# The low part of the q/k split taken on GpSimd instead of VectorE

### Which function is being tuned?

```python
xn = layernorm(x)
# left branch: one attention + mixture-of-experts layer
h = rmsnorm(xn, attn_norm_w)
q, k, v = h @ w_q, h @ w_k, h @ w_v          # 16 query heads, 4 key/value heads of 16
q, k = rope(q), rope(k)
attn = softmax(causal(q @ k.T / 4))
y = xn + (attn @ v) @ w_o
hm = rmsnorm(y, moe_norm_w)
s = y + top2_of_8_experts(hm)                # silu(hm @ w1) * (hm @ w3) @ w2
# right branch: gated FFN, inner width 704
g = silu((silu(xn @ gate_w.T * gate_s) * (xn @ up_w.T * up_s)) @ down_w.T * down_s)
out = x + s * g
```

### Which lines change?

The low part's subtraction is moved from VectorE's program to GpSimd's. On GpSimd the low part of tile 2j-3 comes at the start of iteration j, ahead of the cosine products, and that of tile 2j-2 behind them, ahead of `hd_lo`. The other programs stand as they were; `parts_out` is now raised by GpSimd.

```diff
@@ gpsimd
+                def part_low(i):
+                    pool.wait_ge(pmid_done.sem, pmid_done.at(b, i + 1))
+                    t = slice(i * P, (i + 1) * P)
+                    nc.gpsimd.tensor_tensor(qkT[:, 6:9, t], rr[:, i % 2, :, :], qkT[:, 3:6, t], ALU.subtract)\
+                        .then_inc(parts_out.sem, 1)
+
@@ gpsimd, before the first scores of the first batch
                     pool.wait_ge(ra_done.sem, ra_done.at(b, TILES))
+                    pool.wait_ge(parts_out.sem, parts_out.at(b, TILES))
                     nc.gpsimd.memset(ks[SROWS:SROWS + MROWS, :, :], -1.0).then_inc(ones_done, 1)
@@ gpsimd, FFN loop
                 for j in range(CHUNKS * FM):
+                    if 2 <= j <= TILES // 2 + 1:
+                        part_low(2 * j - 3)
                     for i in (2 * j + 2, 2 * j + 3):
                         if i < TILES:
                             rope(i)
+                    if 1 <= j <= TILES // 2:
+                        part_low(2 * j - 2)
@@ vector
-                def part_low(i):
-                    dve.wait_ge(pmid_done.sem, pmid_done.at(b, i + 1))
-                    t = slice(i * P, (i + 1) * P)
-                    nc.vector.tensor_tensor(qkT[:, 6:9, t], rr[:, i % 2, :, :], qkT[:, 3:6, t], ALU.subtract)\
-                        .then_inc(parts_out.sem, 1)
@@ vector, FFN loop
                     if 1 <= j <= TILES // 2:
                         part_rest(2 * j - 2)
-                    if 2 <= j <= TILES // 2 + 1:
-                        part_low(2 * j - 3)
                     if 2 * j < TILES:
                         rope(2 * j)
@@
                     if 1 <= j <= TILES // 2:
-                        part_low(2 * j - 2)
                         part_rest(2 * j - 1)
```

### Where does the old version spend its time?

The page is one execution under the profiler, slowest core; times in us unless marked ns, Lnnn a source line. Parts: engine busy times, 40 slices in busy tenths (PEclk is TensorE's granted clock), DMA queues, the critical chain, the costliest instruction groups (busy, mean ns, idle before and its releaser), DMA issues.

```text
span 1174.2 us, 18673 instructions
## 1 busy us (share of the span) xinstructions
PE 1051.0 (90%) x6624; PEld 631.6 (54%) x6624; DVE 824.9 (70%) x2036; ACT 582.7 (50%) x905; POOL 373.5 (32%) x696
## 2 busy tenths in 40 slices
PE   1588999999998999899998999999999889999997
PEld 1465343368875434337886533335888543333786
DVE  6668888455676888835767788855577688883565
ACT  4453665644353465572335266564335346657242
POOL 6234422132443331223434332212254233112342
PEclk9999999999999999999999999999999999999999
DMA  7275000000119000000025600000011910000002
GB/s 197 67 81 56 2 3 1 20 19 1 57 62 120 9 2 2 1 20 18 18 90 67 70 2 2 2 19 19 1 54 54 116 22 2 2 1 20 19 19 72
DMA packets 49920, 41.30 MB, mean 35 GB/s; under 512 B 9825, under 2 KB 49313, under 8 KB 49825
## 3 DMA queue, kind: packets, MB, share of 16 engines
q1 hardware_dynamic: 49824, 40.08, 19.1%
HBM read 19.74 MB, written 4.19 MB: 20 GB/s over the span
## 4 chain that ended last, share of the span: by engine, by line
PE 60%; DVE 22%; issue 5%; ACT 5%; DMA 3%; SPq 3%; POOL 2%; DVEq 0%; ACTq 0%
PE ps_main L1304 18%; PE ps_acc L1304 10%; PE ps_acc L1564 8%; PE ps_spare L1366 8%; PE ps_main L1538 6%; DVE ps_spare L1078 5%; DVE mxa L1081 5%; PE ps_spare L1304 3%; ACT pexp L910 3%; DMA qs<-qkT 2%; DVE sgf L1124 2%; PE ps_spare L1388 1%; SPq L584 1%; PE ps_spare L1598 1%; SPq L586 1%
## 5 line engine op out<-in xcount | busy, mean ns | idle before, releaser
L910 ACT ACTIVATE pexp<-ps_main 128x1024 f32<-128x1024 f32 (+3 forms) x384 | 293.3, 809 | 172.9 <-PE ps_main L1538 170.6
L1366 PE MATMUL ps_spare<-ks,qs 96*128 96x512 bf16 (+3 forms) x768 | 223.9, 331 | 41.1 <-DVE mxa L1081 12.0
L1081 DVE TENSOR_REDUCE mxa<-ps_spare 128x1 f32<-128x512 f32 (+2 forms) x304 | 198.6, 686 | 56.1 <-PE ps_spare L1370 27.2
L756 POOL TENSOR_SCALAR_AFFINE_SELECT pexp<-pexp 128x256 f32<-128x256 f32 x256 | 103.0, 410 | 355.9 <-ACT pexp L910 353.9
L1366 PEld LDWEIGHTS ps_spare<-ks,qs 96*128 96x128 bf16 x768 | 70.8, 97 | 221.1 <-DVE mxa L1081 77.0
L1538 PE MATMUL ps_main<-qs,ks 99*128 99x512 bf16 (+3 forms) x768 | 175.4, 327 | 5.0 <-ACT pexp L910 4.6
L1078 DVE CUSTOM_DVE_ANT_0 ps_spare<-ps_spare,causal 128x384 f32<-128x384 f32 (+1 forms) x256 | 156.3, 641 | 22.0 <-PE ps_spare L1366 20.5
L1564 PE MATMUL ps_acc<-pexp,vt 128*32 128x512 f32 (+3 forms) x1536 | 163.3, 498 | 1.0 <-POOL pexp L756 0.8
L764 POOL TENSOR_TENSOR gu_lo<-sgm,gu_hi 128x512 fp32r<-128x512 f32 x64 | 83.0, 1297 | 202.2 <-ACT gu_hi L929 202.2
L929 ACT ACTIVATE gu_hi<-sgm 128x512 fp32r<-128x512 f32 x64 | 40.5, 632 | 167.2 <-DVE sgm L1285 167.2
L1538 PEld LDWEIGHTS ps_main<-qs,ks 99*128 99x128 bf16 x768 | 65.6, 98 | 69.9 <-ACT pexp L910 33.7
(11 more groups left out here) (220 smaller groups left out, 2126.4 us busy)
## 6 DMA issues: line engine op xcount, KB each, us to landing
xr<-in_L_attn_x_dram SPq DMA_DIRECT2D x100, 128.0 KB, 2.2
qs<-qkT SPq DMA_DIRECT2D x96, 128.0 KB, 7.9
out_dram<-x SPq DMA_DIRECT2D x16, 256.0 KB, 2.3
ks<-qkT SPq DMA_DIRECT2D x48, 64.0 KB, 6.5
stage_w<-in_L_attn_w_dram SPq DMA_DIRECT2D x4, 512.0 KB, 4.9
stage_w<-in_L_attn_w_dram SPq DMA_DIRECT2D x1, 1024.0 KB, 5.8
stage_w<-in_L_ffn_gate_w_dram SPq DMA_DIRECT2D x1, 704.0 KB, 6.0
stage_w<-in_L_ffn_up_w_dram SPq DMA_DIRECT2D x1, 704.0 KB, 7.4
```

Source lines behind the costliest of these rows:

```text
L756: nc.gpsimd.affine_select(out=v, in_=v, compare_op=ALU.is_ge, fill=0.0, base=0, pattern=[[0, 2], [1, P]], channel_multiplier=-1)\
L910: nc.scalar.activation(pexp[:, n % 4, :, 0:w], ps_main[:, 2 * pr:2 * pr + 2, 0:w], ACT.Exp, scale=SCALE).then_inc(exp_done.sem, 1)
L1081: last = nc.vector.reduce_max(dst, ps_spare[:, bank_of(s), 0:nj * kn].rearrange("p (j n) -> p j n", j=nj), AX_X)
L1366: ins = nc.tensor.matmul(o, qs[0:SROWS, c, g * GH + j, (qt - c * CT) * P:(qt - c * CT + 1) * P], ks[0:SROWS, g, k0:k0 + kn], start=True, s ...
```

### What were the times without the change?

| | before |
|---|---|
| time, median of 3 runs | 1174.63 us (1173.91 to 1176.61) |
| profiled execution, its own time | 1175.91 us |
| its span | 1174.2 us |
| TensorE (PE) busy | 1051.0 us, 90% |
| VectorE (DVE) busy | 824.9 us, 70% |
| ScalarE (ACT) busy | 582.7 us, 50% |
| GpSimd (POOL) busy | 373.5 us, 32% |
| chain that ended last, by engine | PE 60%, DVE 22%, issue 5%, ACT 5%, DMA 3%, SPq 3%, POOL 2% |
| low part L1064, 32 times, 128x384 | 546 to 919 ns, median 549 |

### Did it help?

| | before | after |
|---|---|---|
| time, median | 1175.34 us (6 runs, 1173.91 to 1177.12) | 1180.51 us (6 runs, 1179.49 to 1182.18) |
| profiled execution: span | 1174.2 us | 1179.6 us |
| TensorE busy | 1051.0 us | 1055.0 us |
| VectorE busy | 824.9 us | 820.8 us |
| GpSimd busy | 373.5 us | 399.0 us |

The account below looks back on a forecast made before the run. It took the end of low part 3, which the stack transfers and TensorE's first max product await, as the bound. GpSimd's queue delays it 1.0 us in each of four batches: 4 x 1.0 us gives 1178.6 us, range 1175.0 to 1184.0.

Parts of the forecast that it names:

- the end hangs on low part 3: FFN loop at each batch's head: the end is set by when tile 3's low part is done, 348.94 before.
- VectorE, relieved, would lengthen this wait: TensorE's wait for the first stack transfer, 1.8 us: what VectorE gains behind low part 3 only lengthens it.
- GpSimd's queue would delay low part 3: GpSimd in the FFN loop: low part 3 done about 349.9 instead of 348.94, 1.0 us later per batch.
- The step that was mis-sized: FFN loop: VectorE's rope of tiles 4 and 5 and GpSimd's next cosine group (344.79, then 344.3) about 0.5 us earlier.
- four cosine products: GpSimd's cosine group ahead of low part 2 in the FFN loop, put in at 2.17 us.
- low part 2 and hd_lo: GpSimd instructions ahead of low part 3, put in at 0.96 us (an estimate) and 1.29 us.
- 0.2 us of handoffs: Added on GpSimd's way to the end of low part 3: 349.7, with handoffs about 349.9.
- The rival: Max products start late without cost; VectorE's shorter turns bring the FFN loop forward 1 us per batch: 1170.6 us; faster 0.11.

### Why was the prediction right, and where its terms were off?

The main cause, shown: the change makes the low part of tile 3 ready 1.23 us later in each batch, and the transfers that stack q and k, and with them the first max product, hang on it. Four times 1.23 us is 4.9 us, beside 5.2 us measured. With the low part of tile 3 alone moved ahead of one 1.25 us subtraction on GpSimd, and all else as in the change, the kernel took 1175.94 us, as before the change (ratio 1.0002, 0.9992 to 1.0012). With only tiles 4 to 7 on GpSimd it took 1175.93 us, with only tiles 0 to 3 there 1181.42 us.

- That the end hangs on low part 3 and not on VectorE's load, the step on which the forecast of a slower kernel rested: right. TensorE stood 1.8 us for the first transfer before, 1.7 us after; the delay passed on. That VectorE, relieved, would lengthen this wait did not come, as it gained hardly any time.
- That GpSimd's queue would delay low part 3 by about 1.0 us per batch: right in kind, 1.23 us measured. The sum hid two errors of opposite sign.
- The step that was mis-sized: VectorE's rope of tiles 4 and 5 was to come 0.5 us earlier, and GpSimd's next cosine group with it. The rope did start earlier, 11.13 us behind the start of VectorE's rope products of tiles 0 and 1 instead of 11.91. But its products took 2.56 us instead of 1.30, because two of them waited out a GpSimd instruction each, and so the next cosine group began 0.47 us later (347.19 - 332.96 = 14.23 us, 344.79 - 331.03 = 13.76 before) where 0.5 us earlier was forecast. This is +0.96 us per batch that the prediction left out.
- The other way: four cosine products took, start to start, 1.82 us instead of the 2.17 put in, as VectorE's low part no longer ran beside them (with it the third took 0.94 us, without it 0.63), -0.35 us; low part 2 and hd_lo, start to start, took 0.88 and 1.22 us instead of 0.96 and 1.29, -0.15 us; 0.2 us of handoffs were not needed. +0.96 - 0.35 - 0.15 - 0.2 is about +0.3 us, and the 1.0 us became 1.23. That the total came so near is in part luck: the terms were off by up to 1 us each and cancelled.
- The rival, by which the late start of the max products costs nothing as the freed VectorE brings the FFN loop forward: wrong. 32 low parts, 19.3 us of busy time, were taken off VectorE, and its busy time fell only from 824.9 to 820.8 us, mainly since its rope products grew from 29.6 to 42.3 us. And when low part 3 was ready as early as before, with every low part still on GpSimd, the kernel took 1175.94 us, no less than before. Where GpSimd's work was added to the kernel before and nothing taken off VectorE, the kernel took 1187.01 us, 11.5 more.

The Trainium skill, "SBUF — State Buffer", section "Who interferes with whom", says that a VectorE instruction with two inputs in SBUF contends with a GpSimd instruction that reads SBUF, and that one with at most one such input, outside certain modes, does not. The trace agrees: rope products (two SBUF inputs) went from 1.30 to 2.56 and 3.26 us, while rr and the FFN's product, whose other input is in PSUM, stayed at 0.54 to 0.56 and at 0.73 to 0.75 us, also beside a GpSimd instruction. The Trainium skill, "GPSIMD Engine Reference", section "Engine selection", puts two-input elementwise work on GpSimd at about twice VectorE's time; here one low part took 0.92 to 0.98 us on GpSimd and 0.55 us on VectorE, 1.7 times.

What is left of the 5.2 us, 0.3 us, lies within the spread. One execution, the profiled one, can be taken apart. Its batches lost 1.93, 1.35, 0.91 and 1.26 us, counted between the starts of VectorE's first rope products, so 1.23 us is what a batch loses only about. Of the first batch's loss 0.83 us is the clock: TensorE waited 2.06 us there for the transfers (1.65 before) and then ran at a lower clock for a time. The row by stretch after the change (start:end, us, busy us of PE, PEld, DVE, ACT and POOL, granted clock, DMA share, GB/s), and the same four matmuls in the chains of the two kernels, after first:

```profile
84.00:86.00 2.00, 2.00 (x10) 1.26 (x8) 1.03 (x2) 0.00 (x0) 0.00 (x0) 0.50 1.15 124
```

```profile
83.55 1.83 PE ps_main L1306 x4
```

```profile
82.36 1.00 PE ps_main L1304 x4
```

The four matmuls took 0.83 us longer. How often this happens over all executions was not measured, but the clock is no rival for the main cause: in the kernel with tiles 4 to 7 on GpSimd the mean granted clock was 0.994, 0.998 before, and the time that of before; and in the profiled execution with tiles 0 to 3 there the clock was full behind the first batch's transfers (1.00 from 84 to 88 us), and the loss was there all the same.

### What carries over to other kernels?

Before work is moved to an engine with idle time, look at who waits for its result and what stands ahead of it in the new engine's program: here 68% idle time did not help, since the one piece that transfers hung on came behind 1.25 us of work that nobody needed yet. Moving that one piece forward won back everything. And VectorE gains less than is taken from it if the work goes to GpSimd: 19.3 us were taken off and 4.1 us remained.

### What did the runs show of the hardware that was not expected?

- A VectorE instruction with two SBUF inputs waited out the GpSimd subtraction that was under way, and the next one the next subtraction: products that take 0.18 to 0.28 us undisturbed took 0.82 and 1.00 us, each ending 0.14 to 0.15 us behind the GpSimd instruction beside it. Where GpSimd subtractions that nobody reads were added to the kernel before, a low part on VectorE took 1.24 us instead of 0.55.
- GpSimd is slowed as well: four cosine products took 2.17 us beside VectorE's low part and 1.85 us without it. The difference sits in the one product that began while the low part was under way, 0.94 us instead of 0.63.
- After TensorE had stood still for 1.7 to 3.5 us, its granted clock fell to 0.50 (1.2 GHz) more than once, but not each time: in the changed kernel it fell behind a stand of 2.51 us in the second batch and stayed at 1.00 behind one of 2.52 us in the third. With the idle subtractions on GpSimd it fell at each stand of 3.45 us, exactly where TensorE set the pace, and four matmuls took 1.71 us instead of 0.93. A delay upstream can so cost more than its own length.
